# A second Ea buffer, paid for with k2row and rnrow, in a fused attention and feed-forward kernel

### Which function is being tuned?

```python
# x: (4, 4096, 1024); 16 heads, 64 values each of Q, K, V and G
P = layernorm(x) @ W_in + b_in          # split per head into Q, K, V, G
dist = sqrt(max(q2 + k2 - 2 * Q @ K.T, 0))
W = (EPS + dist) ** -2                  # EPS = 1e-4
W = W / (EPS + sum(W, -1))
x = x + concat_heads(G * (W @ V)) @ W_out + b_out
x = x + layernorm(x) @ sign(weight).T
```

### What was edited?

Ea gets a second buffer, and the wait on the subtraction before moves: the first exponential waits for the subtraction two pairs back, the second one (Ebc, still one buffer) for that of the pair before. The room comes from k2row, which goes from two buffers to one, with one DMA semaphore, and from rnrow, which is left out: its values go into rsrow, and the DMA that fills rsrow waits in addition for the two copies into rnhl of the epilogue before.

```diff
-    k2row = [salloc(f"k2row{i}", [1, 512], BF16, side="right") for i in range(2)]
+    k2row = salloc("k2row0", [1, 512], BF16, side="right")
     Lb = [salloc(f"Lb{i}", [128, 2048], F32, side="right") for i in range(2)]
-    Ea = salloc("Ea0", [128, 2048], F32, side="right")
+    Ea = [salloc(f"Ea{i}", [128, 2048], F32, side="right") for i in range(2)]
     Ebc = salloc("Ebc", [128, 2048], BF16, side="right")
...
-    rnrow = salloc("rnrow", [1, 512], F32, side="right")
...
                 def ev(e, ppt, sl=sl):
-                    return e.tensor_copy(out=k2row[sl][:], in_=ppt[0:1, :])
+                    return e.tensor_copy(out=k2row[:], in_=ppt[0:1, :])
                 pp_cycle([mm], ev, pe_waits=[(s_sqt, sqtn)],
-                         ev_waits=[(s_k2dma[sl], s_k2dma[sl].n)], ev_inc=s_sqf[sl])
+                         ev_waits=[(s_k2dma[0], s_k2dma[0].n)], ev_inc=s_sqf[sl])
...
     def emit_c24(s):
         st("scalar", lambda e, s=s: e.activation(
-            out=Ea[:], in_=Lb[s % 2][:], func=AF.Exp, scale=-1.0),
-           waits=[(s_c1, 2 * s + 2), (s_c3, s)], inc=s_c2)
+            out=Ea[s % 2][:], in_=Lb[s % 2][:], func=AF.Exp, scale=-1.0),
+           waits=[(s_c1, 2 * s + 2), (s_c3, max(0, s - 1))], inc=s_c2)
         st("scalar", lambda e, s=s: e.activation(
             out=Ebc[:], in_=Lb[s % 2][:], func=AF.Exp, scale=-1.5, bias=LN2EPS),
-           waits=[], inc=s_c2)
+           waits=[(s_c3, s)], inc=s_c2)
...
     def emit_c3(s):
         st("vector", lambda e, s=s: e.tensor_tensor(
-            out=wb[s % 2][:], in0=Ea[:], in1=Ebc[:], op=ALU.subtract),
+            out=wb[s % 2][:], in0=Ea[s % 2][:], in1=Ebc[:], op=ALU.subtract),
            waits=[(s_c2, 2 * s + 2), (s_wcons, max(0, 4 * s - 4))], inc=s_c3)
...
         st("gpsimd", lambda e, asl=asl: e.dma_start(out=rsrow[:], in_=A_sb[asl][64:65, :]),
-           waits=[(s_e1, e1n), (s_rn, s_rn.n)], inc=s_rsd, inc_n=16)
+           waits=[(s_e1, e1n), (s_rn, s_rn.n), (s_epi, max(0, s_epi.n - 2))],
+           inc=s_rsd, inc_n=16)
...
-        st("scalar", lambda e: e.activation(out=rnrow[:], in_=rlrow[:], func=AF.Exp, scale=-1.0),
+        st("scalar", lambda e: e.activation(out=rsrow[:], in_=rlrow[:], func=AF.Exp, scale=-1.0),
            waits=[(s_rn, s_rn.n)], inc=s_rn)
```

More of the change, by code:

```diff
@@ L402, in ev @@
                 def ev(e, ppt, sl=sl):
-                    return e.tensor_copy(out=k2row[sl][:], in_=ppt[0:1, :])
+                    return e.tensor_copy(out=k2row[:], in_=ppt[0:1, :])
                 pp_cycle([mm], ev, pe_waits=[(s_sqt, sqtn)],
-                         ev_waits=[(s_k2dma[sl], s_k2dma[sl].n)], ev_inc=s_sqf[sl])
+                         ev_waits=[(s_k2dma[0], s_k2dma[0].n)], ev_inc=s_sqf[sl])
                 k2t = s_sqf[sl].n
                 if kind == "k2":
-                    st("gpsimd", lambda e, hb=hb, n=n, sl=sl: e.dma_start(
-                        out=Kaug[hb][65:66, n * 512:(n + 1) * 512], in_=k2row[sl][:]),
+                    st("gpsimd", lambda e, hb=hb, n=n: e.dma_start(
+                        out=Kaug[hb][65:66, n * 512:(n + 1) * 512], in_=k2row[:]),
                        waits=[(s_sqf[sl], k2t), (s_hbf[hb], h // 2), (s_aug1, AUG1)],
-                       inc=s_k2dma[sl], inc_n=16)
+                       inc=s_k2dma[0], inc_n=16)
                 else:
-                    st("gpsimd", lambda e, hb=hb, n=n, sl=sl: e.dma_start(
-                        out=Qaug[hb][64:65, n * 512:(n + 1) * 512], in_=k2row[sl][:]),
+                    st("gpsimd", lambda e, hb=hb, n=n: e.dma_start(
+                        out=Qaug[hb][64:65, n * 512:(n + 1) * 512], in_=k2row[:]),
                        waits=[(s_sqf[sl], k2t), (s_hbf[hb], h // 2)],
-                       inc=s_k2dma[sl], inc_n=16)
+                       inc=s_k2dma[0], inc_n=16)
         st("vector", lambda e: e.nop(), waits=[(s_ppf, s_ppf.n), (s_ptf, s_ptf.n)], inc=s_prj)
@@ L541, in emit_epilogue @@
            waits=[(s_rsd, rsn)], inc=s_rn)
-        st("scalar", lambda e: e.activation(out=rnrow[:], in_=rlrow[:], func=AF.Exp, scale=-1.0),
+        st("scalar", lambda e: e.activation(out=rsrow[:], in_=rlrow[:], func=AF.Exp, scale=-1.0),
            waits=[(s_rn, s_rn.n)], inc=s_rn)
         rnn = s_rn.n
-        st("vector", lambda e: e.tensor_copy(out=rnhl[:, 0:512], in_=rnrow[:]),
+        st("vector", lambda e: e.tensor_copy(out=rnhl[:, 0:512], in_=rsrow[:]),
            waits=[(s_rn, rnn), (s_bc, s_bc.n)], inc=s_epi)
-        st("vector", lambda e: e.tensor_tensor(out=rnhl[:, 512:1024], in0=rnrow[:],
+        st("vector", lambda e: e.tensor_tensor(out=rnhl[:, 512:1024], in0=rsrow[:],
                                                in1=rnhl[:, 0:512], op=ALU.subtract),
@@ L625, in build_nc @@
     CH_C1 = s_c1.n
-    sfree("Htmp", "T1b", "rnhl", "rnrow", "rlrow", "rsrow", "A_sb1", "A_sb0",
-          "wb1", "wb0", "Ebc", "Ea0", "Lb1", "Lb0",
-          "k2row1", "k2row0", "KQsq1", "KQsq0", "ebv",
+    sfree("Htmp", "T1b", "rnhl", "rlrow", "rsrow", "A_sb1", "A_sb0",
+          "wb1", "wb0", "Ebc", "Ea1", "Ea0", "Lb1", "Lb0",
+          "k2row0", "KQsq1", "KQsq0", "ebv",
           "Wbf1", "Wbf0", "Wst1", "Wst0", "Gt1", "Gt0", "Vs1", "Vs0",
```

### Where does the old version spend its time?

The page is one execution under the profiler, slowest core; times in us unless marked ns, Lnnn a source line. Parts: engine busy times, 40 slices in busy tenths (PEclk is TensorE's granted clock), DMA queues, the critical chain, the costliest instruction groups (busy, mean ns, idle before and its releaser), DMA issues.

```text
span 4988.0 us, 44905 instructions; the slowest of 8 cores (4952.9 to 4988.0 us)
## 1 busy us (share of the span) xinstructions
PE 2709.9 (54%) x11472; PEld 1055.6 (21%) x11472; DVE 2170.2 (44%) x2630; ACT 3012.1 (60%) x2321; POOL 145.6 (3%) x300
## 2 busy tenths in 40 slices
PE   1166465655556555646565555655564656555526
PEld 0022121222212121212122221212121212211202
DVE  4544444444444444444444444444444444433254
ACT  2128586676757575757676675757575766677000
POOL 0000000000000000000000000000000000000000
PEclk9986575656565666657575766565665757555656
DMA  2200000000000000000000000000000000000311
GB/s 76 63 16 1 9 2 1 10 1 10 2 10 1 9 2 10 1 9 2 1 10 1 10 2 9 1 9 2 10 1 7 4 1 8 1 1 3 101 34 68
DMA packets 41379, 64.11 MB, mean 13 GB/s; under 512 B 12992, under 2 KB 29376, under 8 KB 40128
## 3 DMA queue, kind: packets, MB, share of 16 engines
q1 hardware_dynamic: 31680, 58.79, 3.7%
q0 software_dynamic: 9472, 2.45, 0.3%
HBM read 50.39 MB, written 8.39 MB: 12 GB/s over the span
## 4 chain that ended last, share of the span: by engine, by line
ACT 38%; DVE 25%; PE 19%; issue 11%; DMA 6%; DVEq 1%; ACTq 0%; SPq 0%; POOLq 0%
DVE wb L504 17%; ACT Ea L496 16%; ACT Ebc L499 16%; PE pp L334 6%; PE pA L518 4%; ACT Lb L490 3%; PE pS L481 3%; DMA Wst<-w_in 2%; DMA rsrow<-A_sb 2%; PE pS L818 1%; PE pS L664 1%; PE pp L399 1%; DVE A_sb L531 1%; DVE KQsq L391 1%; ACT rlrow L540 1%
## 5 line engine op out<-in xcount | busy, mean ns | idle before, releaser
L504 DVE TENSOR_TENSOR wb<-Ea,Ebc 128x2048 bf16<-128x2048 f32 x512 | 1173.3, 2292 | 724.7 <-ACT Ebc L499 716.0
L490 ACT ACTIVATE Lb<-pS 128x1024 f32<-128x1024 f32 x1024 | 1017.2, 1011 | 686.5 <-PE pS L481 685.0
L518 PE MATMUL pA<-wb,Vs 128*65 128x512 bf16 x2048 | 825.0, 546 | 954.6 <-DVE wb L504 954.5
L496 ACT ACTIVATE Ea<-Lb 128x2048 f32<-128x2048 f32 x512 | 977.7, 1910 | 359.2 <-DVE wb L504 324.8
L499 ACT ACTIVATE Ebc<-Lb 128x2048 bf16<-128x2048 f32 x512 | 969.1, 1893 | 0.0
L481 PE MATMUL pS<-Qaug,Kaug 66*128 66x512 bf16 x2048 | 912.0, 549 | 56.9 <-POOLq L419 56.5
L518 PEld LDWEIGHTS pA<-wb,Vs 128*65 128x65 bf16 x2048 | 291.5, 143 | 1469.3 <-issue 1437.5
L334 PE MATMUL pp<-XnT,Wbf 128*64 128x512 bf16 x2048 | 536.9, 411 | 25.6 <-DVE Wbf L319 25.6
L365 PEld LDWEIGHTS pp<-Wbf,XnT 128*128 128x128 bf16 x4096 | 287.0, 129 | 255.8 <-issue 249.0
L372 DVE CAST Vs<-pp 128x64 bf16<-128x64 f32 x512 | 113.4, 222 | 466.9 <-PE pp L365 465.3
L365 PE MATMUL pp<-Wbf,XnT 128*128 128x64 bf16 x4096 | 301.7, 235 | 3.7 <-DVE Vs L372 3.7
(11 more groups left out here) (85 smaller groups left out, 1234.7 us busy)
## 6 DMA issues: line engine op xcount, KB each, us to landing
xst<-x SPq DMA_DIRECT2D x32, 512.0 KB, 4.1
Wst<-w_in SPq DMA_DIRECT2D x128, 128.0 KB, 2.1
XT<-xT SPq DMA_DIRECT2D x8, 1024.0 KB, 16.9
y<-XT SPq DMA_DIRECT2D x32, 256.0 KB, 2.5
wst<-w_out SPq DMA_DIRECT2D x8, 512.0 KB, 4.6
wst<-w_ffn SPq DMA_DIRECT2D x8, 512.0 KB, 4.3
Kaug<-k2row POOLq DMA_DIRECT2D x128, 1.0 KB, 1.5
H<-Htmp POOLq DMA_DIRECT2D x32, 64.0 KB, 1.9
```

The costliest lines, as they stand in the source:

```text
L490: st("scalar", lambda e, ps=ps, sb=(r // 2) % 2, half=r % 2: e.activation(out=Lb[sb][:, half * 1024:half * 1024 + 1024], in_=pS[ps][:], fu ...
L496: st("scalar", lambda e, s=s: e.activation(out=Ea[:], in_=Lb[s % 2][:], func=AF.Exp, scale=-1.0), waits=[(s_c1, 2 * s + 2), (s_c3, s)], in ...
L504: st("vector", lambda e, s=s: e.tensor_tensor(out=wb[s % 2][:], in0=Ea[:], in1=Ebc[:], op=ALU.subtract), waits=[(s_c2, 2 * s + 2), (s_wcon ...
L518: st("tensor", lambda e, hb=hb, stile=stile, ws=s % 2, half=r % 2, k=k, bk=bk: e.matmul(pAb[bk][0:65, :], Vs[hb][:, stile * 65:stile * 65 ...
```

### How fast was the old version?

| what | value |
|---|---|
| time, median of 2 runs | 4976.5 us (4974.23 to 4978.77) |
| the profiled execution's own time | 4989.57 us |
| its span, slowest core (core 3) | 4988.0 us |
| spans of the 8 cores | 4952.9 to 4988.0 us |
| mean granted TensorE clock, by core | 0.646 to 0.652 of full speed |
| busy: TensorE matmul / VectorE / ScalarE | 2709.9 / 2170.2 / 3012.1 us |
| chain that ended last: ScalarE / VectorE / TensorE | 38% / 25% / 19% |

### What happened to the run time?

Change in run time: -1.5%.

| what | before | after |
|---|---|---|
| time, median | 4976.37 us (6 runs, 4966.1 to 4982.87) | 4902.15 us (7 runs, 4885.21 to 4906.2) |
| ratio | 1 | 0.9849, interval 0.9833 to 0.9865 |
| profiled execution: span of the slowest core | 4988.0 us (core 3) | 4890.3 us (core 7) |
| mean span of the 8 cores | 4967.9 us | 4883.6 us |
| granted TensorE clock, by core | 0.646 to 0.652 | 0.656 to 0.666 |

What follows compares the result with a forecast made beforehand. The prediction took the V slots to be bound by a ScalarE and VectorE cycle of 6.27 us a pair, closed by the one Ea buffer. 4976 - 108 + 12 gave about 4880; it predicted 4882 us, range 4825 to 4945.

Steps and rivals of the forecast that it cites:

- 108 us gain: Pairs beside V groups and in the last head, 270 of 512: 0.4 us gained a pair, 108 us.
- 12 us loss: Norm groups back to back in head 0's projection: the single k2row costs about 1 us in each of 12 groups.
- What bound the V slots before: V slots, 16 pairs a head: a ScalarE and VectorE cycle of Ea, Ebc, wb, Ea again, repeating every 6.27 us.
- What binds them after: V slots: ScalarE's own work, 5.7 to 5.8 us, and a TensorE path about as long, 11.8 us for two pairs.
- forecast of 5.87 us a pair: V slots with the second Ea buffer: estimated 5.87 us a pair, a gain of 0.4 us.
- The first term that was mis-sized: Pairs beside V groups: about 15 x 16 pairs, each gaining 0.4 us.
- The second: Last head: 30 pairs, each gaining 0.4 us.
- The Q, K, G and norm slots: Attention pairs outside the V slots and last head: nothing expected; in K slots two pairs take 13.38 us, Ea's waits off the path.
- the long wait: At a head's start, behind the weight casts: 10.43 us, 156 us over 15 heads; the path goes on through TensorE, not Ea.

Runs made afterwards that it cites:

- the 13 later runs: The kernel before, unchanged, run 13 times more beside the follow-up experiments: median 4971.13 us.

### Why was the prediction right, and which terms were off?

The main cause: the second Ea buffer took ScalarE's first exponential out of the cycle exponential, second exponential, subtraction, first exponential. With the old wait put back and everything else of the change kept, the kernel took 4989.5 us, 18 us more than the kernel before took beside it (4971.1), while the whole change took 74 us off (4976.4 to 4902.2), so that the freed wait alone is worth about 93 us; the idle time of ScalarE before that exponential, released by the subtraction, went from 324.8 us to 0.4 and returned as 326.3 us.

- **The forecast** was 4882 us, between 4825 and 4945, as the sum of a 108 us gain and a 12 us loss. The time was 4902 us, 1.5% faster. Direction and mechanism held; the gain was 93 to 95 us, some 14 less than put, and the loss 18 to 20 us, 6 to 8 more.
- **What bound the V slots before** was read rightly as that cycle, 6.27 us. With seven of eight matmuls of the V groups left out of the kernel before, those pairs stayed at 6.27 us, and the time did not fall (4979.7 us).
- **What binds them after** was read rightly too: a path over TensorE that spans two pairs, from the subtraction through the product with the values, two V groups and two score products to the logarithm and both exponentials. It was put at 11.8 us for two pairs; the trace has 12.14 where the clock is at its lower level, as the hand-offs between the engines come to 0.65 us and not the 0.3 that 11.8 left for them. With seven of eight matmuls of the V groups left out of the changed kernel these pairs went from 5.92 to 5.70 us and the time fell by 54 us. That the forecast of 5.87 us a pair came so near to 5.92 is partly luck: the path behind it was taken at the lower clock, and there two pairs take 12.09 us on average, 6.04 each (worked out over the 8 cores, for a granted clock up to 0.51). The mean is lower because the clock stands higher in part of these slots: two pairs over which it is above 0.6 take 11.6 to 11.9 us.
- **The first term that was mis-sized** is 240 pairs beside V groups at 0.40 us, 96 us. A head has 14 such pairs clear of an epilogue, not 16, and each gained 0.35 us (6.27 to 5.92): 14 x 15 x 0.35 is 73 us. The two with an epilogue in them gain nothing (the three steps of a head with an epilogue went from 14.36 to 14.47 us): ScalarE waits there for a row to come back by DMA (398.6 us in 64 places before, 399.7 after).
- **The second** was too small: the last head, without projections, gained 0.58 us a pair, to ScalarE's own 5.69 us, in 28 pairs 16 us where 12 were put.
- **The loss** from one row buffer for the norms was put at 12 us, at about 1 us a group; it is 7 us, 0.65 us a group. But the loss among the attention steps was left out: at the epilogues the DMA of the row sums, which got a further wait, starts 0.07 us later. All in all the other edits cost 18 us in the run with the old wait put back: 7 before the first pair, 6 in the steps with an epilogue, and 5 more among the pairs beside the other groups, whose cause stays open.
- **The Q, K, G and norm slots** were said to gain nothing: 6.99 to 6.97 and 8.80 to 8.79 us a pair. At the head starts the long wait only moved, from the first exponential (10.4 us each time) to the second (8.1 us); the step into the next head took 28.9 us before and after.
- **The sum of the trace** (pairs -89.6 us, first pair 7.2 us later) is 82 us and the mean span of the cores fell by 84 us; the ratio of the runs says 75, with 67 to 83 in its interval. The profiled execution of the kernel before was a long one: its mean span is 4967.9 us, that of the 13 later runs 4961.5. The seven runs of the changed kernel have 4886.0, 75.5 us less than those. That accounts for the difference; which of the terms hold it stays open.

A gap that repeats before the same instruction through a whole stretch was the sign here. The Trainium skill's page "Perfetto Trace Analysis", section "Optimization Strategy", says that such consistent bubbles can mean there isn't enough SBUF or PSUM for the next tile, in buffer count or tile size. This case agrees: the 0.65 us before the first exponential of the pairs beside V groups vanished with the second buffer.

### What carries over to other kernels?

Write down each cycle that a single buffer closes, with its length, and beside it the next longest one, over as many steps as it really spans; the gain of a second buffer is the difference of the two, here 6.27 against 5.68 to 6.07 us a pair. Count only those steps in which the first cycle is the longest, and leave out the ones that an epilogue or another queue holds. A wait that disappears is not yet time: of 325 us here 189 came back as other waits, and 40 as short gaps.

### What did the hardware show that was not expected?

Less work for TensorE made the kernel before slower. With seven of eight V matmuls left out it took 0.19% longer (0.10% to 0.28%; 4979.7 us beside 4971.1), though the pairs beside them kept their 6.27 us to the hundredth. The dies of that run (spans and mean granted clock):

```profile
die 0 (median of its cores): 4972.8 us, clock 0.629
die 1 (median of its cores): 4968.9 us, clock 0.632
```

Before they were at 0.647 and 0.649. Most of the added time lies in the pairs with an epilogue (14.36 to 14.53 us), and a lesser part beside the other groups, where TensorE is on the path. In the epilogue pairs the granted clock fell from 0.567 to 0.533 (worked out, mean over the 8 cores). A lower clock fits the added time, but it was not isolated. The Trainium skill's page "TensorE: Matmul & The Clock Gate", Part 1, says that "the default state is throttled, and activity releases the throttle"; the fall of the mean clock with the work left out agrees with that.
